# Rounded product triples in the first attention, reordered row norms, and a last feed-forward taken chunk by chunk

## The chip, the cores and the metric

The kernel runs on one core of one Trainium2 chip. The metric is the device time of one execution in microseconds (us). Engines: PE is TensorE, DVE is VectorE, ACT is ScalarE, POOL is GpSimd, SP is the engine that issues most transfers.

## The reference, cut to what matters

The input is 8 sequences of 512 rows of 256 numbers. Four blocks follow one another, each added to its input, each behind a layer normalisation:

```python
x = x + attn0(layernorm(x))   # Q, K = xpos(X @ W_Q), xpos(X @ W_K); V = X @ W_V; one head of 256
                              # softmax(Q K^T) * 0.9**|i-j|, then @ V
x = x + moe(layernorm(x))     # 8 experts, the best one per row, 256 -> 1024 -> 256
x = x + attn1(layernorm(x))   # 16 heads of 16, causal, rotary
x = x + layers(layernorm(x))  # two layers: local attention (8 heads of 64), gated feed-forward 256 -> 2 x 682 -> 256
```

Inside the feed-forward of the layers: `h = h @ w1 + b1; a, g = split(h); x = x + (a * gelu(g)) @ w2 + b2`.

## The kernel before, in words

The kernel is one program with a phase for each block. Each engine has its own instruction list, written out by hand in the order in which it is to run; the engines meet at semaphores (`wait_ge` on one engine, `then_inc` on an instruction of another). An engine executes its list in order, so an instruction that waits holds up everything behind it on that engine. Sequences are worked on in pairs (streams s = 0 and 1), four pairs in all.

**First attention (`phase_attn0`).** Rows lie 128 to a partition set, four tiles `t` a sequence. For each pair VectorE normalises the rows (`first_stats`, `first_norm`, into `xn`), TensorE transposes them (`transposes`, line 337) into PSUM banks 0 and 1 of the stream, ScalarE copies them out (`xnT_out`, line 303) as `xnT`. TensorE then multiplies: `project(s, 0, ..)` is the query, `project(s, 1, ..)` the key (line 353, 4 matmuls of 128x512 for each stream), `values` (line 360, 8 matmul pairs of 128x256). VectorE multiplies by the rotation tables (`rotate`, line 212), GpSimd adds (line 290), then come scores (line 372), `flip` (381), `output` (390) for four query tiles `qt`, with VectorE's `row_max`, `decayed` (223) and `residual` (229). At the end of a pair the residual rows are measured and normalised again (`second_stats`, `second_norm`, line 79 into `prods`), transposed (`second_transposes`, 400) and routed (`route`, 407, matmuls of 8 columns). The end of one pair and the beginning of the next are interleaved: TensorE's order is last outputs, transposes of the next pair, its query product of stream 0, second transposes, query product of stream 1, routing. The operands are full float32, and a 128x512 matmul of these stands in the trace as two records. The small weights and tables are loaded once, through ScalarE's queue (`CONSTS`).

**Second attention (`phase_attn1`).** Here too a pair at a time. `first_norm` adds the experts' gathered rows to the residual rows (line 1009), measures both streams (lines 55, 68, 71 through `row_stats`) and normalises both (line 79). GpSimd raises the variances to the power -1/2 in between (`power_first`, line 915). For the first pair this stands at the start of the phase; for the others VectorE does it for the next pair right after its last row maxima, while the last chunk of heads is still on TensorE, ScalarE and GpSimd. GpSimd's list has `ban_keys` (line 964, the causal mask on the exponentials) for each part of a chunk, and the two `power_first` of the next pair at one fixed point between the last part of chunk 6 and the first part of chunk 7:

```python
if u == UNITS + 5 and pair+1 < PAIRS:
    for s in range(NS):
        power_first(s, pair + 1)
```

TensorE's product of probabilities and values (`output`, line 1290) waits for the mask of its part; scores for the next part (line 1275) stand behind it. At the start of the phase TensorE transposes both streams before it projects the first.

**The layers (`phase_layers`).** Sixteen halves (one sequence in one layer each); the feed-forward of half n - 1 is interleaved with the attention of half n. Its operands are already kept as rounded high and low parts, and `product` issues three matmuls (lines 2122 to 2124). `hidden` makes twelve products (gate and value of six chunks of 128 units) into three PSUM banks; `take_out` copies gates out on ScalarE (line 2030) and values on VectorE (1793); then `gelu` (2037), `gated` (1801), `high` (2042), `low_units` (1807), and `contract` (four row tiles, each six chunks). The last half's feed-forward has no attention beside it: the loops run to `HALVES + 1`, all copies come first, then gelus, gates and splits, and `contract` waits for all six chunks.

## Time and profile before

| | |
|---|---|
| median of 3 runs | 2541.02 us (2537.96 to 2543.17) |
| the profiled execution | 2549.92 us, its span 2548.2 us |
| granted TensorE clock, mean | 0.938 of 2.4 GHz |
| TensorE, VectorE, ScalarE, GpSimd busy | 90%, 61%, 52%, 36% |
| first attention | about 15 to 283 us |
| routing and experts | to about 599 us |
| second attention | about 602 to 1215 us |
| layers | to the end; last store issued at 2544.8 us |

Busy shares are averages over stages with different limits. What a stage is worth is read from that stage's own timeline: which engine waits there, and for whom. The clock is 1.00 at 2.4 GHz and 0.50 at 1.2 GHz.

### The profile page before, as it was taken

What the parts mean: (1) busy time and instruction counts of PE and PEld (TensorE: products, weight loads), DVE (VectorE), ACT (ScalarE), POOL (GpSimd) and SP (SyncE); (2) the same over time, 40 slices, a digit from 0 to 9 for tenths busy, and PEclk for the clock granted to TensorE, in tenths of its full rate; (3) what the DMA queues carried; (4) which work ended last, traced back from release to release, by engine and by line L of the source; (5) the groups of instructions that cost most, each with busy time, mean ns of one, the idle gap of its engine ahead of it and who ended that gap; (6) DMA issues with size and microseconds to landing.
All of it is one profiled execution on the core that took longest, in us unless ns stands there. A gap on an engine that the chain in (4) does not pass through costs nothing.

```text
span 2548.2 us, 45050 instructions
## 1 busy us (share of the span) xinstructions
PE 2288.1 (90%) x15746; PEld 1738.7 (68%) x15746; DVE 1544.3 (61%) x4777; ACT 1312.5 (52%) x3211; POOL 921.1 (36%) x1363
## 2 busy tenths in 40 slices
PE   7999599996788887878699999999999999999997
PEld 4666499995445363544577777777777777777776
DVE  5555522224666747564667677776777776777764
ACT  1112033332655755465555675656755666566662
POOL 2221122212434433332544344333544544434441
PEclk9999699998788988878899999999999999999998
DMA  3222311112002010100200000000001000000000
GB/s 131 100 99 83 129 36 36 36 34 83 18 3 67 3 54 16 34 35 11 88 9 18 18 1 18 17 18 18 35 26 62 26 10 18 26 26 26 1 18 25
DMA packets 75937, 96.39 MB, mean 38 GB/s; under 512 B 6114, under 2 KB 69091, under 8 KB 75459
## 3 DMA queue, kind: packets, MB, share of 16 engines
q1 hardware_dynamic: 70786, 81.89, 9.6%
q0 software_dynamic: 3408, 9.31, 1.3%
q8 instruction: 130, 2.13, 0.3%
q10 hardware_dynamic: 1520, 2.31, 0.3%
q14 instruction: 93, 0.75, 0.1%
HBM read 62.69 MB, written 30.28 MB: 36 GB/s over the span
## 4 chain that ended last, share of the span: by engine, by line
PE 27%; DVE 9%; ACT 8%; issue 5%; POOL 3%; DMA 0%; DVEq 0%; SPq 0%; POOLq 0%; ACTq 0%
PE l_free L2122 4%; PE l_free L2124 3%; PE l_free L2123 3%; PE l_out L2237 3%; PE l_score L2197 2%; POOL l_probs L1632 2%; PE l_turned L2218 2%; DVE l_work L1801 2%; DVE l_probsT L1727 2%; DVE l_u_low L1807 2%; PE l_turned L2122 1%; PE l_turned L2124 1%; PE l_turned L2123 1%; ACT l_probs L2005 1%; PE l_turned L2171 1%
## 5 line engine op out<-in xcount | busy, mean ns | idle before, releaser
L1632 POOL TENSOR_SCALAR l_probs<-l_probs,l_rinv 128x256 f32<-128x256 f32 (+1 forms) x512 | 222.2, 453 | 229.6 <-DVE l_rinv L1787 229.5
L1062 DVE CUSTOM_DVE_ANT_0 c_raw<-cbank,c_later 128x256 f32<-128x256 f32 (+3 forms) x512 | 218.6, 487 | 73.6 <-PE cbank L1249 72.9
L2005 ACT ACTIVATE l_probs<-l_probs,l_nmax 128x256 f32<-128x256 f32 (+1 forms) x512 | 240.0, 474 | 26.0 <-DVE l_nmax L1782 26.0
L1165 ACT ACTIVATE c_cprobsT<-cbank 128x384 f32<-128x384 f32 (+1 forms) x384 | 180.9, 525 | 90.5 <-PE cbank L1275 90.4
L1782 DVE CUSTOM_DVE_ANT_0 l_probs<-l_score,mask,l_inv 128x256 f32<-128x256 f32 (+1 forms) x512 | 200.0, 447 | 28.4 <-PE l_score L2197 27.7
L2122 PE MATMUL l_free<-l_part,l_w_high 128*128 128x512 f32 x384 | 166.1, 432 | 9.6 <-DVE l_probsT L1727 6.5
L2122 PE MATMUL l_free<-l_wqkv_high,l_yT 128*128 128x512 f32 x384 | 159.0, 414 | 1.8 <-DVE l_part L1706 1.8
L1765 DVE COPY l_probsT<-l_turned 128x512 f32<-128x512 f32 (+1 forms) x128 | 79.8, 624 | 132.6 <-PE l_turned L2218 81.8
L964 POOL TENSOR_SCALAR_AFFINE_SELECT c_cprobsT<-c_cprobsT 128x256 f32<-128x256 f32 x256 | 99.3, 410 | 160.5 <-ACT c_cprobsT L1165 158.2
L2123 PE MATMUL l_free<-l_yT,l_w_high 128*128 128x512 f32 x384 | 153.1, 399 | 0.0
L2124 PE MATMUL l_free<-l_part,l_w_low 128*128 128x512 f32 x384 | 152.8, 398 | 0.0
L2123 PE MATMUL l_free<-l_wqkv_low,l_yT 128*128 128x512 f32 x384 | 152.1, 396 | 0.0
L2124 PE MATMUL l_free<-l_wqkv_high,l_part 128*128 128x512 f32 x384 | 152.0, 396 | 0.0
L718 PE MATMUL h_bank<-m_xsT,m_w1s 128*128 128x128 f32 x1248 | 148.5, 278 | 0.3 <-issue 0.3
L718 PEld LDWEIGHTS h_bank<-m_xsT,m_w1s 128*128 128x128 f32 x1248 | 145.2, 195 | 0.8 <-issue 0.7
L643 POOL DMA_INDIRECT m_xs<-xn_d,source x39 | 64.4, 1652 | 217.0 <-PE xT_bank L706 181.5
L2197 PE MATMUL l_score<-l_kT,l_flipped 64*128 64x256 f32 (+1 forms) x1024 | 129.9, 372 | 13.3 <-DVE l_nmax L1782 13.3
L727 PE MATMUL y_bank<-w,m_hT 128*128 x624 | 141.0, 379 | 0.0
L2237 PE MATMUL l_out<-l_probsT,l_v 128*64 128x128 f32 x1792 | 129.2, 284 | 12.6 <-ACT l_oT L2023 12.6
L1275 PE MATMUL cbank<-c_cqT,c_ckT 64*128 64x256 f32 (+2 forms) x512 | 97.3, 413 | 46.5 <-ACT c_cprobsT L1165 39.2
L662 DVE TENSOR_TENSOR m_y<-y_bank,b 128x256 f32<-128x256 f32 x39 | 16.6, 425 | 200.4 <-PE y_bank L727 200.4
L693 ACT ACTIVATE m_hT<-h_bank,m_b1s 128x128 f32<-128x128 f32 x312 | 88.9, 368 | 85.1 <-PE h_bank L718 73.2
(263 smaller groups left out, 5849.9 us busy)
## 6 DMA issues: line engine op xcount, KB each, us to landing
w<-in_W1T SPq DMA_DIRECT2D x8, 1024.0 KB, 7.9
w<-in_W2T SPq DMA_DIRECT2D x8, 1024.0 KB, 11.4
ys_d<-m_y SPq DMA_DIRECT2D x39, 128.0 KB, 1.7
xn_d<-a_prods SPq DMA_DIRECT2D x8, 512.0 KB, 3.1
c_came<-x_d SPq DMA_DIRECT2D x8, 512.0 KB, 5.0
y_d<-c_raw SPq DMA_DIRECT2D x8, 512.0 KB, 3.7
early_rows<-y_d SPq DMA_DIRECT2D x8, 512.0 KB, 3.7
l_came<-y_d SPq DMA_DIRECT2D x8, 512.0 KB, 3.9
```

What stands on the lines that cost most here:

```text
L718: last = pe.matmul(h_bank[2 * (j % 2) + h][:, f, :], w1s[j % 2][:, c, (4 * h + f) * P:(4 * h + f + 1) * P], xsT[:, j % 2, c, :], start=c = ...
L727: last = pe.matmul(y_bank[j % 2][:, 0:D], hT[:, j % 2, f, :], w, start=f == 0, stop=f == FC - 1)
L1062: last = dve.tensor_tensor_reduce(raw[:, CHUNKS - NS + s, h * 2 * P:h * 2 * P + wide], score_place("scores", u, s)[:, h * 2 * P:h * 2 * P ...
L1165: act.activation(probsT[s][:, c % 2, i, k0:k0 + w], turned_place(j, s)[:, 0:w], ACT.Exp).then_inc(probs_ready[s], 1)
L1632: pool.tensor_scalar(a, a, rinv[:, j, r, h:h + 1], 1.0, ALU.mult, ALU.mult).then_inc(normed, 1)
L1782: dve.tensor_tensor_reduce(probs[:, j % 2, r, h, 0:width], score_bank[r][:, 2 * P * h:2 * P * h + width], ban, inv[s][:, w, head:head + 1] ...
L2005: act.activation(a, a, ACT.Exp, bias=nmax[:, j, r, h:h + 1], scale=-1.0, accum_out=rsum[:, j % 2, r, h:h + 1])\
L2122: pe.matmul(out, a[0], b[0], start=start, stop=False)
L2123: pe.matmul(out, a[0], b[1], start=False, stop=False)
L2124: return pe.matmul(out, a[1], b[0], start=False, stop=stop)
L2197: last = pe.matmul(score_bank[half][:, 2 * P * h:2 * P * h + width * P], qT[s][r, p, w * P:(w + 1) * P], kT[s][r, p, k0 * P:(k0 + width) * ...
L2237: last = pe.matmul(out_bank[DH2 * half:DH2 * (half + 1), at:at + P], v[s][:, k0 + k, head:head + DH2], probsT[:, j % 2, half, 2 * h + k, : ...
```

## The change

Four edits. In the first attention the normalised rows and the three weight matrices are kept as a rounded part and a remainder, and every projection matmul becomes three matmuls of parts (low x high, high x high, high x low). ScalarE rounds the weights once and VectorE subtracts; for the rows, ScalarE's copy rounds and VectorE subtracts for every pair (`low_rows`). The remainders lie in the space of the raw values (`paired`). The transposes of the next pair move ahead of the last two outputs in TensorE's list, and VectorE's `low_rows` ahead of its last two residuals. In the second attention `first_norm` is reordered: stream 0 is normalised before stream 1 is measured. In the layers the last half's feed-forward leaves the common loop of VectorE and ScalarE and goes chunk by chunk; `contract` waits for each chunk in its first row tile, in all halves.

```diff
@@ -97,17 +97,24 @@
             return [sem(f"{name}{s}") for s in range(NS)]
-        wq = sb("wq", [P, DC, D])
-        wk = sb("wk", [P, DC, D])
-        wv = sb("wv", [P, DC, D])
+        def paired(name, shape, other, other_shape):
+            offset = -(-nc.sbuf_base // 32) * 32
+            sb(f"{name}_space", other_shape)
+            return nc.alloc_sbuf_tensor_at(f"a_{name}", shape, F32, offset=offset), nc.alloc_sbuf_tensor_at(f"a_{other}", other_shape, F32R, offset=offset)
+        weights = [paired(f"w{n}", [P, DC, D], f"w{n}_low", [P, DC, D]) for n in "qkv"]
+        wq, wk, wv = (raw for raw, _ in weights)
+        w_high = [sb(f"w{n}_high", [P, DC, D], F32R) for n in "qkv"]
+        w_split = [[low, high] for (_, low), high in zip(weights, w_high)]
         wr = sb("wr", [P, DC, EXPERTS])
...
         rows_of = [stream("rows", [P, NT, D]), stream("other_rows", [P, NT, D])]
-        xn = stream("xn", [P, NT, D])
-        xnT = stream("xnT", [P, DC, L])
+        xn, xnT_low = zip(*[paired(f"xn{s}", [P, NT, D], f"xnT_low{s}", [P, DC, L]) for s in range(NS)])
+        xnT = stream("xnT", [P, DC, L], F32R)
         qT, kT = stream("qT", [P, DC, L]), stream("kT", [P, DC, L])
@@ -129,6 +136,7 @@
         var2_ready, rstd2_ready, x2_ready, x2T_psum, x2T_ready = (sem2(n) for n in ("var2_ready", "rstd2_ready", "x2_ready", "x2T_psum", "x2T_ready"))
         xn_ready, xnT_psum, xnT_ready = sem2("xn_ready"), sem2("xnT_psum"), sem2("xnT_ready")
+        xnT_split, w_rounded, w_ready = sem2("xnT_split"), sem("w_rounded"), sem("w_ready")
         qk_psum, qk_mults, qk_ready = sem2("qk_psum"), sem2("qk_mults"), sem2("qk_ready")
@@ -195,6 +203,22 @@
                 dve.wait_ge(consts_in, 16 * len(CONSTS))
+                def low_rows(s, pair):
+                    dve.wait_ge(xnT_psum[s], pair * DC + DC)
+                    for c in range(DC):
+                        dve.wait_ge(xnT_ready[s], pair * DC + c + 1)
+                        dve.tensor_tensor(xnT_low[s][:, c, :], bank[s][c][:], xnT[s][:, c, :].bitcast(F32), ALU.subtract).then_inc(xnT_split[s], 1)
+                def low_weights(k):
+                    dve.wait_ge(w_rounded, k + 1)
+                    dve.tensor_tensor(w_split[k][0][:], weights[k][0][:], w_high[k][:].bitcast(F32), ALU.subtract).then_inc(w_ready, 1)
+                low_rows(0, 0)
+                low_weights(0)
+                low_rows(1, 0)
+                low_weights(1)
+                low_weights(2)
                 for pair in range(PAIRS):
@@ -247,6 +271,9 @@
                             if qt:
                                 decayed(s, qt - 1)
+                        if qt == NT and pair + 1 < PAIRS:
+                            for s in range(NS):
+                                low_rows(s, pair + 1)
                         for s in range(NS):
@@ -304,8 +331,12 @@
                 for dst, src in CONSTS:
                     act.dma_start(dst[:], src).then_inc(consts_in, 16)
-                for s in range(NS):
-                    xnT_out(s, 0)
+                xnT_out(0, 0)
+                act.wait_ge(consts_in, 16 * len(CONSTS))
+                act.activation(w_high[0][:], wq[:], ACT.Copy).then_inc(w_rounded, 1)
+                xnT_out(1, 0)
+                for raw, high in ((wk, w_high[1]), (wv, w_high[2])):
+                    act.activation(high[:], raw[:], ACT.Copy).then_inc(w_rounded, 1)
                 for pair in range(PAIRS):
@@ -329,6 +360,12 @@
             @block.tensor
             def _(pe):
+                def product(out, a, b, start, stop):
+                    pe.matmul(out, a[0], b[1], start=start, stop=False)
+                    pe.matmul(out, a[1], b[1], start=False, stop=False)
+                    return pe.matmul(out, a[1], b[0], start=False, stop=stop)
                 def transposes(s, pair):
@@ -344,21 +381,26 @@
                     def project(s, i, trip):
                         if i == 0:
-                            pe.wait_ge(xnT_ready[s], trip * DC + DC)
+                            pe.wait_ge(xnT_split[s], trip * DC + DC)
                         elif trip:
                             pe.wait_ge(logits_read[s], trip)
-                        wp = (wq, wk)[i][:].rearrange("p c (n two) -> p c two n", two=2)
+                        if trip == 0:
+                            pe.wait_ge(w_ready, i + 1)
+                        low, high = (w[:].rearrange("p c (n two) -> p c two n", two=2) for w in w_split[i])
                         for j in range(2):
                             for c in range(DC):
-                                last = pe.matmul(bank[s][2 * i + j][:], wp[:, c, j, :], xnT[s][:, c, :], start=c == 0, stop=c == DC - 1)
+                                last = product(bank[s][2 * i + j][:], [low[:, c, j, :], high[:, c, j, :]],
+                                               [xnT_low[s][:, c, :], xnT[s][:, c, :]], c == 0, c == DC - 1)
                         last.then_inc(qk_psum[s], 1)
                     def values(s):
                         pe.wait_ge(qk_mults[s], pair * 8 + 4)
+                        if pair == 0:
+                            pe.wait_ge(w_ready, 3)
                         for t in range(NT):
                             for c in range(DC):
-                                last = pe.matmul(bank[s][t // 2][:, (t % 2) * D:(t % 2 + 1) * D], xnT[s][:, c, t * P:(t + 1) * P],
-                                                 wv[:, c, :], start=c == 0, stop=c == DC - 1)
+                                last = product(bank[s][t // 2][:, (t % 2) * D:(t % 2 + 1) * D], [a[s][:, c, t * P:(t + 1) * P] for a in (xnT_low, xnT)],
+                                               [w[:, c, :] for w in w_split[2]], c == 0, c == DC - 1)
                             if t % 2:
@@ -421,12 +463,12 @@
                             if qt:
                                 flip(s, qt - 1)
+                        if qt == NT and pair + 1 < PAIRS:
+                            for s in range(NS):
+                                transposes(s, pair + 1)
                         for s in range(NS):
                             if qt:
                                 output(s, qt - 1)
-                    if pair + 1 < PAIRS:
-                        for s in range(NS):
-                            transposes(s, pair + 1)
                     if pair + 1 < PAIRS:
@@ -1002,17 +1044,27 @@
                     def first_norm(trip):
                         rows = rows_of[trip % 2]
-                        for s in range(NS):
+                        def whole_rows(s):
                             if trip:
...
                             dve.wait_ge(y_in[s], trip * (16 * NT) + 16 * NT)
                             dve.tensor_tensor(rows[s][:], came[s][:], rows[s][:], ALU.add).then_inc(x2_ready[s], 1)
+                        def row_measure(s):
                             dve.wait_ge(x2_ready[s], trip + 1)
                             row_stats(dve, chain, var_ready[s], lambda t: [rows[s][:, t, :]], stats[s], mv[s], ve[s])
-                        for s in range(NS):
+                        def row_norm(s):
                             for ins in normalised_rows(dve, rstd_ready[s], trip + 1, lambda t: [rows[s][:, t, :]], mv[s], rstd[s],
                                                        lambda t: [xn[s][:, t, :]]):
                                 ins.then_inc(xn_ready[s], 1)
+                        whole_rows(0)
+                        row_measure(0)
+                        whole_rows(1)
+                        row_norm(0)
+                        row_measure(1)
+                        row_norm(1)
@@ -1792,10 +1844,13 @@
                     dve.tensor_copy(uT[s][:, c, :], free_bank[k % 3][:]).then_inc(a_out[s], 1)
-                def gated(n, c):
+                def gated(n, c, alone=False):
                     s, pair, layer, _ = place(n)
                     if c == 0:
                         dve.wait_ge(b1_in, 16 * (layer + 1))
+                    if alone:
+                        dve.wait_ge(a_out[s], pair * UC + c + 1)
+                    elif c == 0:
                         dve.wait_ge(a_out[s], pair * UC + UC)
@@ -1863,7 +1918,7 @@
                 invert(0, 0)
                 rotations(0, lambda: None)
-                for n in range(HALVES + 1):
+                for n in range(HALVES):
                     att, ffn, more = n < HALVES, n > 0, n + 1 < HALVES
@@ -1930,6 +1985,14 @@
                     elif att:
                         low_rows(n)
+                for c in range(UC):
+                    take_out(HALVES - 1, 2 * c + 1)
+                    gated(HALVES - 1, c, alone=True)
+                    if c:
+                        low_units(HALVES - 1, c - 1)
+                low_units(HALVES - 1, UC - 1)
+                for tile in range(NT):
+                    add_rows(HALVES - 1, tile)
@@ -2029,10 +2092,13 @@
                     act.activation(gate[s][:, c, :], free_bank[k % 3][:], ACT.Copy).then_inc(g_out[s], 1)
-                def gelu(n, c):
+                def gelu(n, c, alone=False):
                     s, pair, layer, _ = place(n)
                     if c == 0:
                         act.wait_ge(b1_in, 16 * (layer + 1))
+                    if alone:
+                        act.wait_ge(g_out[s], pair * UC + c + 1)
+                    elif c == 0:
                         act.wait_ge(g_out[s], pair * UC + UC)
@@ -2064,7 +2130,7 @@
                 first_rotation(0)
                 rotations(0, lambda: None)
-                for n in range(HALVES + 1):
+                for n in range(HALVES):
                     att, ffn, more = n < HALVES, n > 0, n + 1 < HALVES
@@ -2114,6 +2180,12 @@
                     elif att:
                         high_rows(n)
+                for c in range(UC):
+                    take_out(HALVES - 1, 2 * c)
+                    gelu(HALVES - 1, c, alone=True)
+                    if c:
+                        high(HALVES - 1, c - 1)
+                high(HALVES - 1, UC - 1)
@@ -2293,11 +2365,12 @@
                     if first == 0:
                         pe.wait_ge(w2_split, layer + 1)
-                        pe.wait_ge(u_ready[s], pair * UC + UC)
                     for t in range(first, end):
...
                             pe.wait_ge(y2_ready[s], pair * NT + t - 1)
                         for c in range(UC):
+                            if t == 0:
+                                pe.wait_ge(u_ready[s], pair * UC + c + 1)
                             last = product(turned_bank[t % 2][:, 0:D], [a[:, c, t * P:(t + 1) * P] for a in (u_high[s], u_low[s])],
...
```

## Rows read from the trace of the kernel before

**Rows 1.** The page, busy us (share of the span) and instructions of each engine
```profile
PE 2288.1 (90%) x15746; PEld 1738.7 (68%) x15746; DVE 1544.3 (61%) x4777; ACT 1312.5 (52%) x3211; POOL 921.1 (36%) x1363
```

**Rows 2.** PE's timeline at a joint: start us, us, engine, line [idle before]
```profile
69.25 3.72 PE L390 MATMUL bank<-a_v,a_probsT 128*128 128x256 f32 x16 [1.66 <-DVE a_probsT L223]
72.81 1.91 PE L337 MATMUL bank<-ident,a_xn 128*128 128x128 f32 x16
74.59 3.71 PE L353 MATMUL bank<-a_xnT,a_wq 128*128 128x512 f32 x8
78.13 2.85 PE L400 MATMUL bank<-ident,a_prods 128*128 128x128 f32 x16
80.82 3.60 PE L353 MATMUL bank<-a_xnT,a_wq 128*128 128x512 f32 x8
84.26 4.16 PE L407 MATMUL bank<-a_wr,a_qT 128*128 128x8 f32 x32
88.27 9.96 PE L353 MATMUL bank<-a_xnT,a_wk 128*128 128x512 f32 x16
98.07 7.07 PE L360 MATMUL bank<-a_wv,a_xnT 128*128 128x256 f32 x32
```

**Rows 3.** VectorE's timeline at the same joint
```profile
77.33 2.83 DVE L79 TENSOR_SCALAR a_prods<-a_rows,a_mv,a_rstd 128x256 f32<-128x256 f32 x8
...
88.56 4.88 DVE L212 TENSOR_TENSOR a_prods<-bank,a_xpos 128x512 f32<-128x512 f32 x8
```

**Rows 4.** Stretches: length, busy us by engine, granted clock, DMA share, GB/s
```profile
88.30:93.00 4.70, 4.70 (x7) 2.12 (x8) 4.54 (x9) 0.00 (x0) 3.07 (x3) 0.50 1.03 393
```

**Rows 5.** PE's timeline, rounded products in the layers
```profile
1523.41 0.39 PE L2123 MATMUL l_free<-l_wqkv_low,l_yT 128*128 128x512 f32 x1
...
1524.80 0.39 PE L2123 MATMUL l_free<-l_wqkv_low,l_yT 128*128 128x512 f32 x1
```

**Rows 6.** VectorE's timeline, second attention's row norms
```profile
619.10 2.83 DVE L79 TENSOR_SCALAR c_came<-c_cx,c_cmv,c_crstd 128x256 f32<-128x256 f32 x8
...
734.47 1.40 DVE L55 BATCH_NORM_STATS2 c_cstats<-c_yrow 128x6 f32<-128x256 f32 x4
...
739.12 2.86 DVE L79 TENSOR_SCALAR c_came<-c_yrow,c_cmv,c_crstd 128x256 f32<-128x256 f32 x8 [2.63 <-POOL c_crstd L915]
```

**Rows 7.** GpSimd's timeline, second attention
```profile
616.10 1.95 POOL L915 TENSOR_TENSOR c_crstd<-c_cve,minus_half 128x4 f32<-128x4 f32 x1 [3.72 <-DVE c_cve L71]
...
738.03 2.18 POOL L915 TENSOR_TENSOR c_crstd<-c_cve,minus_half 128x4 f32<-128x4 f32 x2
...
740.05 0.81 POOL L964 TENSOR_SCALAR_AFFINE_SELECT c_cprobsT<-c_cprobsT 128x256 f32<-128x256 f32 x2
```

**Rows 8.** PE's timeline, second attention
```profile
623.23 1.88 PE L1204 MATMUL cbank<-c_wqkv,c_cprobsT 128*128 128x512 f32 x4
...
742.47 1.93 PE L1290 MATMUL cbank<-c_cprobsT,c_cv 128*32 128x512 f32 x8
```

**Rows 9.** PE's timeline at the end of the kernel
```profile
2524.00 0.40 PE L2124 MATMUL l_free<-l_part,l_w_low 128*128 128x512 f32 x1
...
2533.36 0.55 PE L2122 MATMUL l_turned<-l_w_high,l_u_high 128*128 128x256 f32 x1 [8.96 <-DVE l_u_low L1807]
...
2538.21 0.29 PE L2124 MATMUL l_turned<-l_w_high,l_u_low 128*128 128x256 f32 x1
...
2543.97 0.28 PE L2124 MATMUL l_turned<-l_w_high,l_u_low 128*128 128x256 f32 x1
```

**Rows 10.** VectorE's timeline at the end of the kernel
```profile
2524.44 0.69 DVE L1793 COPY l_work<-l_free 128x512 f32<-128x512 f32 x1 [2.15 <-PE l_free L2124]
...
2525.22 1.41 DVE L1801 SCALAR_TENSOR_TENSOR l_work<-l_work,l_b,l_flipped 128x512 f32<-128x512 f32 x2
...
2531.74 1.47 DVE L1807 TENSOR_TENSOR l_u_low<-l_work,l_u_high 128x512 fp32r<-128x512 f32 x2
```

**Rows 11.** ScalarE's timeline at the end of the kernel
```profile
2526.00 0.63 ACT L2042 ACTIVATE l_u_high<-l_work 128x512 fp32r<-128x512 f32 x1 [0.96 <-DVE l_work L1801]
```

## The prediction

> **What bounds the kernel now.** I read the busy table first: TensorE is busy 90% of the span [rows 1], so I looked for the three places the diff touches and asked of each which wait ends last there, in the timelines of each engine, then in the clock's table.
>
> In the first attention, at the joint between two pairs of sequences, TensorE runs without a gap except once: 1.66 us before the last outputs, for the decayed probabilities [rows 2]. The reader should follow the order there: last outputs, transposes of the next rows, query product of stream 0, second transposes, query product of stream 1, routing, key products, value products. The second transposes wait for VectorE's normalised rows [rows 3], and at present the two steps ahead of them (5.3 us) cover that. So TensorE is the bound, but with VectorE's chain just behind it.
>
> In the second attention the next pair's rows are normalised while the last chunk of the present pair is still under way; VectorE has time there, while GpSimd is what the chunk waits on [rows 6, 7, 8]. At the end of the kernel TensorE stands idle for 8.96 us between the last hidden product and the last contraction [rows 9].
>
> **Products of parts.** A full-width 128x512 matmul shows as two records, issued every 0.43 us: 8 records from 80.82 to 84.26 are 4 matmuls of 0.86 us [rows 2]. Rounded operands run elsewhere in this kernel: six products from 1523.41 to 1524.80, 0.232 us each [rows 5]; with 256 columns 48 from 2538.21 to 2543.97, 0.12 us each [rows 9]. Three products are thus 0.70 us against 0.86, or 0.36 against 0.43 for the values (16 matmuls in 6.9 us from 98.07 [rows 2]). One query or key product (4 matmuls) gains 0.66 us, the values of one stream (8) 0.57; a pair 4 x 0.66 + 2 x 0.57 = 3.8 us, four pairs 15.1 us of TensorE work.
>
> The rows show that three products cost 81% of one full-width matmul [rows 2, 5]. The Trainium skill, FP8 and Floating Point Precision, section TensorE Precision Notes, has true FP32 take four passes through the array, so three would be 75%. By the rule a pair would gain 5.2 us and four 20.7; by the rows 15.1, which I use.
>
> **First pair.** The weights must now be rounded by ScalarE (0.63 us for 128x512, [rows 11]) and subtracted by VectorE (0.69, nearest row: the low units of [rows 10]) before the first query product. Part hides behind the second stream's transposes; I take 1.1 us late, between 0 and 1.4. Key and value weights follow while TensorE multiplies. Gain 3.8 - 1.1 = 2.7 us.
>
> **Each of the three joints.** The transposes (1.8 us from 72.81 to 74.59 [rows 2]) move into the 1.66 us idle stretch, so they cost nothing there and the outputs stay where they are. VectorE gets four subtractions of 128x512 ahead of its last residuals, about 0.6 us each (its 128x512 products from accumulators run 0.61 apart, [rows 3]); they lie in the time in which it waits for the outputs, ending about when the second output lands; I take no delay, at worst 0.5 us. So the normalised rows still come from 77.33 on [rows 3]. TensorE now ends the query product of stream 0 at 72.8 + 2.8 = 75.6 and must wait for the first normalised tile at about 77.7: the 1.8 us moved and the 0.66 us gained turn into a wait of 2.1 us, and the second transposes end at about 80.7 instead of 80.82. After that it gains 0.66 (query), 1.32 (keys), 1.14 (values): with the 0.1, 3.2 us. Behind the keys stand VectorE's rotations, 0.61 us each (8 in 4.88, [rows 3]): 16 of them, 9.8 us, and GpSimd's sums follow; keys and values then take 11.3 us, so TensorE remains last by about 1.5 us.
>
> The clock takes part of this. After routing, whose matmuls are 8 columns wide, the granted clock is 0.50 [rows 4], and the key products take 9.8 us (88.27 to 98.07) instead of 6.9 [rows 2]: 2.9 us lost to one slow stretch. The new wait plus slow-paced transposes (75.6 to 80.7) is another such thin stretch, ahead of the query product and routing. I take half of that loss, 1.4 us a joint, between 0 and 2.9. Gain 1.8 a joint, 5.3 in three. First attention: 8.0 us.
>
> **Second attention, the edit that costs.** VectorE now normalises stream 0 before it measures stream 1. But GpSimd's program is unchanged: its two power operations stand one behind the other, and behind them the masking of the last chunk. At 738.03 it does both in 2.18 us and masks at 740.05 [rows 7]. After the change the first power ends at 739.1, VectorE normalises stream 0 (half of 2.86 us, from 739.12), then measures stream 1 (statistics 1.40 us, aggregation and epsilon together 0.6 more; [rows 6]), which ends at about 742.6; the second power ends at 743.7, both masks at 744.6. TensorE wants them for the product at 742.47 [rows 8], and the scores behind it in program order, ScalarE's exponentials and the chunk's remaining sums wait in turn. About 2.1 us here; the other two pairs repeat the pattern with slightly less, so 5.9 us in three. Bounds: 0 if somebody else were late anyway, 3 x 3.6 if the whole wait of GpSimd counted.
>
> At the start of this stage the order matters as well. Today stream 0 is normalised at 619.10, both streams in 2.83 us, to 621.9 [rows 6], TensorE starts projecting at 623.23 [rows 8]. The first power runs 616.10 to 618.05 [rows 7]. After: stream 0 normalised 618.1 to 619.5, stream 1 measured to 621.6, second power (1.1) to 622.8, stream 1 normalised to 624.2. TensorE transposes both streams before any projection, so it starts 2.3 us later (1 to 3.5). Nothing is gained by the earlier stream 0. Sum of the stage: 8.2 us lost.
>
> **Last feed-forward by chunks.** Today all twelve hidden products are copied out, then six gelus, gates and splits run in series: last hidden product at 2524.00, first contraction at 2533.36, last at 2543.97 [rows 9]. After, only the last chunk is left: copy from 2524.44 to 2525.13, gate 0.70, rounding 0.63, subtraction 0.70 (with small handovers) to 2527.4 [rows 10, 11]. The first tile's earlier chunks are contracted meanwhile; behind 2527.4 stand 3 + 54 products of 0.12 us, 6.8 us: end at 2534.3 against 2544.1, 9.8 us. Per chunk VectorE now has 2.1 us and ScalarE 1.9 of work against TensorE's 2.8 (12 products of 0.232), so the hidden products are not slowed. Part of the gain is the clock: the first 22 contraction products ran 0.21 apart after the idle stretch. If a fall remains, it costs up to 2.3. I take 9.6.
>
> Contraction in the earlier fifteen halves may also start by chunk, but the idle time in front of it is the tail's 8.96 [rows 9] and nothing else, so no gain.
>
> **Sum.** -8.0 + 8.2 - 9.6 = -9.4 us. The profiled execution took 2549.92 us (span 2548.2), 0.35% above the median 2541.02; the same difference taken off the median gives about 2532 us, 0.37% faster. A change under about 0.2% (5 us) cannot be told from none here.
>
> **Rivals.**
> A. As summed, 2532 (2528 to 2536). Chance 0.53.
> B. The second attention loses nothing because a later wait absorbs GpSimd's lateness: 2524. For it: TensorE waits in this chunk for ScalarE too. Against: the mask sits in TensorE's program order, so what follows can only move with it. 0.12.
> C. The clock falls at every joint and in the tail: the joints give 0.3 each, the tail 7.5: 2.7 + 0.9 + 7.5 - 8.2 = 2.9, so 2538. For: the slow stretch after routing [rows 4]. Against: the 1.66 us gap did not lower it. 0.17. This is what the Trainium skill (TensorE: Matmul & The Clock Gate, section What's actually happening) would have: throttled is the default, activity releases it. The rows after routing agree.
> D. The joints lose nothing to the clock: 4.2 more, 2528. 0.10.
> E. Slower: the query and key weights are read with a stride of two elements as the stationary side. The load must fit in 0.232 us now, not 0.43. If these products stayed at 0.43 us apart, three cost 1.29 instead of 0.70, 64 times: +38 us, 2570. From about 0.31 us apart the whole is slower than before by 0.2%. Against: the strided loads are hidden today in records as long. 0.05.
> F. Three products take three quarters of a full-width matmul, 0.645 us: 1.4 us more in the first pair, 1.1 at each joint, 2527. Against: the 0.232 of [rows 5]. 0.03. It is the pass count quoted above.
>
> Faster by over 0.2%: 0.45 of A, all of B, D and F, 0.01 of C, 0.71; within: 0.24; slower: 0.05. Range 2524 to 2541, which leaves out E and the edges.
>
> **What the changed profile would show.** Product records of the first attention 0.232 apart; a wait of about 2 us before the second transposes at each joint; the query product of stream 1 partly at clock 0.50; in the second attention a wait of TensorE on GpSimd's mask, about 2 us, three times, with GpSimd idle between its powers; the first projection there 2 us later after the experts; the tail's idle stretch down from 8.96 to about 1.5. The prediction is wrong if the mask is not waited for, if the joints gain their full 3.2, or if strided rounded weights load slowly.

## The result, and the profile after

The changed kernel takes 2531.26 us (median of 16 runs, 2528.35 to 2540.36) against 2542.38 for the kernel before in the same jobs (16 runs, 2537.96 to 2545.22): ratio 0.9962, 95% interval 0.9954 to 0.9970. That is 11.1 us by the medians and 9.7 by the ratio; the forecast was 2532.0, a sum of -9.4. One of the 12 runs of `moved_alone` below took 3747.93 us at a mean granted clock of 0.554, apart from all others; its median and ratio are those of the other eleven.

The two profiles alone would mislead. The profiled execution after took 2531.52 us (span 2529.8), like its median; that of before took 2549.92, 7.5 us above its own. The profile pair thus shows 18.4 us gained where the medians show 11.1. Where those 7 us sit is the main thing the experiments had to find.

The page of after, busy us and instructions of each engine. TensorE is 20 us less busy than in [rows 1]:
```profile
PE 2267.8 (90%) x15874; PEld 1748.3 (69%) x15874; DVE 1555.9 (62%) x4796; ACT 1315.7 (52%) x3214; POOL 922.6 (36%) x1363
```

**First attention.** TensorE's timeline at the first joint after the change, which answers to [rows 2] (start us, us, engine, line, idle before):
```profile
65.08 1.99 PE L374 MATMUL bank<-ident,a_xn 128*128 128x128 f32 x16
66.90 3.72 PE L432 MATMUL bank<-a_v,a_probsT 128*128 128x256 f32 x16
70.27 0.58 PE L365 MATMUL bank<-a_xnT,a_wq_low 128*128 128x512 f32 x1
...
75.54 3.10 PE L442 MATMUL bank<-ident,a_prods 128*128 128x128 f32 x16 [2.12 <-DVE a_prods L79]
78.39 0.48 PE L365 MATMUL bank<-a_xnT,a_wq_low 128*128 128x512 f32 x1
...
81.28 3.63 PE L449 MATMUL bank<-a_wr,a_qT 128*128 128x8 f32 x32
84.77 0.49 PE L365 MATMUL bank<-a_xnT,a_wk_low 128*128 128x512 f32 x1
...
91.31 0.39 PE L365 MATMUL bank<-a_xnT,a_wk_low 128*128 128x512 f32 x1
92.01 0.28 PE L365 MATMUL bank<-a_wv_high,a_xnT_low 128*128 128x256 f32 x1
```
The moved transposes fill the old idle stretch, the outputs follow without a gap, and a wait of 2.12 us stands ahead of the second transposes; the same row has 2.12 and 2.11 us in the other two joints. There the transposes behind the wait take longer, 3.91 us in the second joint:
```profile
135.77 3.91 PE L442 MATMUL bank<-ident,a_prods 128*128 128x128 f32 x16 [2.12 <-DVE a_prods L79]
```
Three products are 0.70 us (the last key product from 91.31 to the first value product at 92.01), the strided weights included. VectorE's timeline there:
```profile
67.36 2.47 DVE L210 TENSOR_TENSOR a_xnT_low<-bank,a_xnT 128x512 fp32r<-128x512 f32 x4
...
70.73 0.48 DVE L253 SCALAR_TENSOR_TENSOR a_rows<-bank,a_rinv,a_rows 128x256 f32<-128x256 f32 x1 [0.24 <-PE bank L432]
...
74.98 2.83 DVE L79 TENSOR_SCALAR a_prods<-a_rows,a_mv,a_rstd 128x256 f32<-128x256 f32 x8
```
The four subtractions end before the second output lands: VectorE still waits 0.24 us for it ahead of its second residual. Its normalised rows come at 74.98 against 77.33 [rows 3]: 2.35 us earlier, which is the first pair's gain. Two stretches with their granted clock (length, busy by engine, clock, DMA share, GB/s), one behind the first joint's routing, one at the second joint's transposes behind the wait:
```profile
85.50:88.50 3.00, 3.00 (x9) 2.33 (x8) 3.00 (x6) 0.00 (x0) 2.07 (x2) 0.50 1.02 411
136.50:139.50 3.00, 3.00 (x15) 2.86 (x16) 1.47 (x5) 1.79 (x3) 0.13 (x1) 0.50 0.64 221
```
In the first joint of after, TensorE is slow for 3.3 us, in the others twice for 3.4 us; in the profile of before it was slow for 6.7 us at each joint [rows 4].

**Second attention.** GpSimd at the first chunk end after the change, which answers to [rows 7]:
```profile
725.34 1.05 POOL L957 TENSOR_TENSOR c_crstd<-c_cve,minus_half 128x4 f32<-128x4 f32 x1
729.83 1.01 POOL L957 TENSOR_TENSOR c_crstd<-c_cve,minus_half 128x4 f32<-128x4 f32 x1 [3.44 <-DVE c_cve L71]
730.80 1.64 POOL L1006 TENSOR_SCALAR_AFFINE_SELECT c_cprobsT<-c_cprobsT 128x256 f32<-128x256 f32 x4
```
TensorE at that chunk end, and at the start of the stage [rows 8]:
```profile
603.04 2.29 PE L1245 MATMUL cbank<-ident,c_came 128*128 128x128 f32 x8 [19.68 <-DVE c_came L79]
607.48 2.30 PE L1245 MATMUL cbank<-ident,c_came 128*128 128x128 f32 x8 [2.14 <-DVE c_came L79]
609.57 2.51 PE L1256 MATMUL cbank<-c_wqkv,c_cprobsT 128*128 128x512 f32 x4
...
731.72 1.93 PE L1342 MATMUL cbank<-c_cprobsT,c_cv 128*32 128x512 f32 x8 [2.73 <-POOL c_cprobsT L1006]
```
GpSimd stands idle for 3.44 us between its two powers, with the masks behind it, and TensorE waits 2.73 us for them. At the start, stream 0 is transposed early, and TensorE then waits 2.14 us for stream 1.

**The end of the kernel**, which answers to [rows 9]; TensorE's timeline:
```profile
2515.41 0.40 PE L2196 MATMUL l_free<-l_part,l_w_low 128*128 128x512 f32 x1
2515.65 0.28 PE L2194 MATMUL l_turned<-l_w_high,l_u_high 128*128 128x256 f32 x1
...
2517.98 0.39 PE L2194 MATMUL l_turned<-l_w_high,l_u_high 128*128 128x256 f32 x1 [0.74 <-DVE l_u_low L1862]
...
2518.77 0.39 PE L2194 MATMUL l_turned<-l_w_high,l_u_high 128*128 128x256 f32 x1 [0.16 <-DVE l_u_low L1862]
...
2525.59 0.27 PE L2196 MATMUL l_turned<-l_w_high,l_u_low 128*128 128x256 f32 x1
```
Idle time is 0.90 us instead of 8.96, the products stand 0.12 us apart but for the two behind the waits, and from the last hidden product to the last contraction it takes 10.18 us instead of 19.97.

### The profile page after: what moved, and what is told of

Its sections match the earlier page's. It is cut to its first block, busy times and chain, and to the rows that moved or that the text cites. A ratio compares the mean times of both kernels' runs of the same rounds, so it can differ in the third digit from the quotient of the medians.

```text
span 2529.8 us, 45343 instructions
## 1 busy us (share of the span) xinstructions
PE 2267.8 (90%) x15874; PEld 1748.3 (69%) x15874; DVE 1555.9 (62%) x4796; ACT 1315.7 (52%) x3214; POOL 922.6 (36%) x1363
## 4 chain that ended last, share of the span: by engine, by line
PE 27%; DVE 9%; ACT 8%; issue 5%; POOL 3%; DMA 0%; SPq 0%; DVEq 0%; POOLq 0%; ACTq 0%
PE l_free L2194 4%; PE l_free L2196 4%; PE l_free L2195 3%; PE l_out L2309 3%; PE l_score L2269 2%; POOL l_probs L1684 2%; PE l_turned L2290 2%; DVE l_probsT L1779 2%; DVE l_work L1856 2%; PE l_turned L2194 1%; PE l_turned L2196 1%; PE l_turned L2195 1%; DVE l_u_low L1862 1%; ACT l_probs L2068 1%; PE l_turned L2243 1%
```

## The experiments

Ratios are to the kernel before in the same job, with a 95% interval. The kernel before had medians of 2542.38, 2541.88, 2541.13 and 2540.47 us in the four jobs, so where runs of different jobs are compared, what the ratios give (of 2542 us) stands beside the difference of the medians.

**The parts one by one.** The first attention alone: the edits of products, splits and transposes of the diff in the kernel before.

```diff
-  pe.matmul(bank[s][2*i+j][:], wp[:, c, j, :], xnT[s][:, c, :], ...)
+  product(bank[s][2*i+j][:], [low[:, c, j, :], high[:, c, j, :]], [xnT_low[s][:, c, :], xnT[s][:, c, :]], ...)
...
+  if qt == NT and pair + 1 < PAIRS:
+      for s in range(NS): transposes(s, pair + 1)
```

> The kernel before with the edits of the first attention only. Theory 1 (the profile pair read as it stands): the part gains the whole 15.1 us of TensorE work saved and nothing is lost to the clock, so about 2527 us, ratio 0.994. Theory 2 (as predicted): a wait of 2.1 us at each joint and lost clock leave 8.0 us, so about 2534 us, ratio 0.9969; the 7 us between the two would then lie in the one profiled execution of the kernel before, which stood 7.5 us above the median. In both, the wait before the second transposes is 2.1 us at each joint.

Measured: 2534.23 us (10 runs), ratio 0.9969 (0.9957 to 0.9981), 7.6 us less. Theory 2 holds.

The last feed-forward alone:

```diff
+  for c in range(UC):
+      take_out(HALVES - 1, 2 * c + 1)
+      gated(HALVES - 1, c, alone=True)
+      if c: low_units(HALVES - 1, c - 1)
```

> The kernel before with the last feed-forward by chunks only. As predicted: the idle stretch of 8.96 us shrinks to about 1 and the time falls by 9.6 to 9.8 us, ratio 0.9962. Rival: the tail's clock falls with the thinner work and 7.5 us are left, ratio 0.997. A second reading of the kernel before's first attention comes with it: if its score products of the four pairs start again at 39.8, 105.0, 170.1 and 235.3 us, the profiled execution of before was no exception in that stage.

Measured: 2531.39 us (8 runs), ratio 0.9957 (0.9942 to 0.9971), 10.5 us less. What TensorE waited for in its last 40 us (total, times, longest):
```profile
PE l_turned L2142 <- DVE l_u_low L1810: 0.9, 2, 0.7
```
The second reading of before's first attention is the find: here its score products start at 40.98, 104.47, 166.26 and 228.06 us, so two of three joints are 3.35 us shorter than in the first profile, and the other 1.7.

The new order of normalisation alone, and the whole change without it (the edit in the names of the change; the kernel before has these steps written out in two loops):

```diff
-  for s in range(NS): whole_rows(s); row_measure(s)
-  for s in range(NS): row_norm(s)
+  whole_rows(0); row_measure(0); whole_rows(1)
+  row_norm(0); row_measure(1); row_norm(1)
```

> The kernel before with the second attention's new order of normalisation only. As predicted: slower by 8.2 us, ratio 1.0032, with TensorE waiting 2.7 us instead of 0.8 for GpSimd's masks at three chunk ends, and the first projection 2.3 us later after the experts. Rival: a later wait absorbs it, ratio 1.000.

Measured: 2552.90 us (6 runs), ratio 1.0044 (1.0029 to 1.0060), 11.0 us more. The mechanism holds; the size came out larger, with the predicted 8.2 just inside the interval (7.4 to 15.2 us). What TensorE waited for at the masks in this stage (604 to 1204 us: total, times, longest), in the kernel before:
```profile
PE cbank L1290 <- POOL c_cprobsT L964: 3.0, 4, 0.8
```
in this run:
```profile
PE cbank L1300 <- POOL c_cprobsT L964: 8.0, 7, 1.7
```
and in the changed kernel:
```profile
PE cbank L1342 <- POOL c_cprobsT L1006: 9.1, 7, 2.7
```
The wait grew by only 5.0 us here. From the first projection to the layers' first transposes the stage takes 606.9 us in this profile, 598.8 in the changed kernel's and 594.4 in that of the kernel before. What the waits don't cover goes along with the clock. This run, in the second pair of the stage:
```profile
798.50:820.00 21.50, 12.47 (x63) 8.16 (x62) 13.99 (x64) 5.88 (x12) 9.28 (x13) 0.50 0.17 50
820.00:833.00 13.00, 11.83 (x58) 5.38 (x58) 7.55 (x35) 7.18 (x15) 3.75 (x12) 0.51 0.01 2
```
The changed kernel in the second pair:
```profile
791.50:819.50 28.00, 19.22 (x90) 10.79 (x92) 17.60 (x77) 10.06 (x20) 11.33 (x19) 0.51 0.14 39
820.00:833.00 13.00, 10.68 (x110) 5.44 (x108) 11.01 (x56) 9.95 (x22) 5.54 (x17) 1.00 0.01 3
```
The kernel before at the same place:
```profile
804.50:831.00 26.50, 18.57 (x87) 10.24 (x87) 17.32 (x76) 8.31 (x16) 9.95 (x16) 0.50 0.14 41
```
The same slow stretch lasts 34.5 us here, 28.0 in the changed kernel and some 27 in the kernel before, in each of three pairs: the clock came back that much later. That the reordering does this is argued from one profile and not isolated: in `tail_alone`, with the old order, one pair of four has such a stretch too (0.50 from 649.50 to 683.00 us).

> The changed kernel with the second attention's old order of normalisation. As predicted: 8.2 us faster than the changed kernel, about 2523 us, ratio 0.9930. Rival: no gain over the changed kernel, 2531 us, ratio 0.9962.

Measured: 2524.74 us (6 runs), ratio 0.9931 (0.9916 to 0.9947): faster than the changed kernel by 6.5 us in the medians and 7.9 in the ratios (0.9962 against 0.9931). The reordering thus costs 6.5 to 7.9 us in this company, near the predicted 8.2, and 11.0 alone. The intervals of these ratios reach up to 4 us to either side, so the times alone don't tell the 11.0 from the 8.2.

**Is the first profile of before the rule?** The kernel before, without an edit, profiled again:

> The kernel before once more, for another profile of its joints. If the slow stretches at the joints differ from one execution to the next, a pair's length (first score product to the next pair's) is again one of 61.8 us (no slow stretch), 63.5 (one of 3.3 us) or 65.1 (one of 6.7 us); if the first profile showed the rule, all three are 65.1.

Measured: one run of 2536.68 us, with the score products of the four pairs at:
```profile
41.42 1.45 PE L372 MATMUL bank<-a_kT,a_qT 128*128 128x512 f32 x3
...
104.91 1.45 PE L372 MATMUL bank<-a_kT,a_qT 128*128 128x512 f32 x3
...
166.70 1.45 PE L372 MATMUL bank<-a_kT,a_qT 128*128 128x512 f32 x3
...
228.49 1.45 PE L372 MATMUL bank<-a_kT,a_qT 128*128 128x512 f32 x3
```
Lengths 63.49, 61.79, 61.79. The key and value products of the second joint, which in the first profile stood at 0.50 for 6.7 us, had the full clock:
```profile
151.00:163.00 12.00, 12.00 (x49) 7.90 (x49) 9.96 (x18) 0.60 (x1) 8.51 (x7) 1.00 0.74 276
```
Four profiles each of the old and the new first attention (the old in the kernel before, tail_alone, norm_alone and before_again; the new in the changed kernel, attention_alone, norm_back and power_late) give these lengths of a pair, first score product to the next pair's:

```
old  65.16 65.15 65.13 | 63.49 61.79 61.80 | 63.49 61.80 63.48 | 63.49 61.79 61.79   mean 63.20
new  60.23 61.09 61.27 | 61.36 61.40 61.41 | 61.46 61.46 61.44 | 61.34 61.38 61.40   mean 61.27
```
The old joint takes 61.8 us at full clock, one slow stretch adds 1.7 and the long one 3.35. The first profile of before had the long one three times: 3 x (65.15 - 63.20) = 5.9 us above the mean, which contains it, while its first score product came 0.9 us early (39.82 against 40.7). As an estimate, 5.0 of its 7.5 us above the median thus lie there. Other stages differ between executions as well: with the old order, the second attention's stage above took 590.8 us in before_again and 596.9 in tail_alone. The new joint is nearly always slow twice.

**Products without the move, and the move without the products.** In the first, TensorE's transposes stay behind the last outputs, and VectorE's subtractions stand behind its last residuals (against the changed kernel):

```diff
+  for s in range(NS):
+      if qt: residual(s, qt - 1)
   if qt == NT and pair + 1 < PAIRS:
       for s in range(NS): low_rows(s, pair + 1)
-  for s in range(NS):
-      if qt: residual(s, qt - 1)
```

> The kernel before with the products of rounded parts in the first attention, and the next rows still transposed behind the last outputs; VectorE's four subtractions stand behind its last residuals. By the prediction's terms: the normalised rows come about 2.4 us later at each joint, so of 3.1 us of work saved there 1.1 remain, with the first pair 6 us at full clock, and less by what the clock takes: 2536 to 2539 us, ratio 0.9975 to 0.999. Rival: the move of the transposes is worth nothing, then as the first attention's part as a whole, 2534 us, ratio 0.9969.

Measured: 2542.42 us (12 runs), ratio 1.0003 (0.9992 to 1.0013). Both expectations missed: no gain shows. VectorE and TensorE at its first joint:
```profile
74.21 2.48 DVE L210 TENSOR_TENSOR a_xnT_low<-bank,a_xnT 128x512 fp32r<-128x512 f32 x4 [0.58 <-ACT a_xnT L330]
...
80.46 2.83 DVE L79 TENSOR_SCALAR a_prods<-a_rows,a_mv,a_rstd 128x256 f32<-128x256 f32 x8
```
```profile
69.31 3.72 PE L432 MATMUL bank<-a_v,a_probsT 128*128 128x256 f32 x16 [1.66 <-DVE a_probsT L247]
...
81.01 3.10 PE L442 MATMUL bank<-ident,a_prods 128*128 128x128 f32 x16 [2.39 <-DVE a_prods L79]
```
The subtractions now stand in the chain to the second transposes, whose rows come 3.1 us later than in [rows 3] (80.46 against 77.33), and the old wait of 1.66 us is there too. Joints of 63.28, 64.28 and 64.38 us, two with two slow stretches: at full clock some 61 us (64.3 less 2 x 1.7, an estimate), 0.9 below the old 61.8 as expected, and the clock takes it.

The move alone is the one hunk of TensorE's order:

```diff
+  if qt == NT and pair + 1 < PAIRS:
+      for s in range(NS): transposes(s, pair + 1)
   for s in range(NS): if qt: output(s, qt - 1)
-  if pair + 1 < PAIRS:
-      for s in range(NS): transposes(s, pair + 1)
```

> The kernel before with the next rows' transposes ahead of the last outputs and nothing else. By the prediction's terms: 0.1 us gained at each joint, and a wait of about 1.5 us ahead of the second transposes in place of the one ahead of the outputs; what the wait costs in clock is all that is left. If it brings half a slow stretch a joint, 1.4 us each, the time rises by 4 us, ratio 1.0016. Rival: the clock doesn't care, 2542 us, ratio 1.000.

Measured: 2544.83 us (median of 11 runs), ratio 1.0012 (1.0002 to 1.0022), 3 us slower. The wait is as expected:
```profile
78.92 3.10 PE L400 MATMUL bank<-ident,a_prods 128*128 128x128 f32 x16 [1.48 <-DVE a_prods L79]
```
Joints 2 and 3 take 64.6 and 64.8 us, slow once at the second transposes and once behind the routing. Alone the two halves bring +0.8 and +3 us, together -7.6: the products need the move to hide VectorE's subtractions, the move alone only exchanges the wait of 1.66 us for one of 1.48, behind which the clock fell in two of three joints.

**GpSimd's program order**, in the changed kernel:

```diff
   if u == UNITS + 5 and pair + 1 < PAIRS:
-      for s in range(NS): power_first(s, pair + 1)
+      power_first(0, pair + 1)
...
+  if pair + 1 < PAIRS: power_first(1, pair + 1)
   for s in range(NS): power_second(s)
```

> The changed kernel with GpSimd's second power operation behind the last chunk's masks. If GpSimd's program order is what costs at the chunk ends, TensorE's wait for the masks falls from 2.73 to under 1 us at each of three and 5.9 us come back; the start of the stage keeps its loss: 2525 us, ratio 0.9935. Rival: VectorE's longer order of its own is what costs, the time stays at 2531 us, ratio 0.9962.

Measured: 2527.38 us (6 runs), ratio 0.9940 (0.9927 to 0.9953), 3.9 us less than the changed kernel in the medians, 5.6 in the ratios. GpSimd masks between its powers, and TensorE's waits at the masks are those of before:
```profile
730.11 1.05 POOL L957 TENSOR_TENSOR c_crstd<-c_cve,minus_half 128x4 f32<-128x4 f32 x1
732.14 0.89 POOL L1006 TENSOR_SCALAR_AFFINE_SELECT c_cprobsT<-c_cprobsT 128x256 f32<-128x256 f32 x2 [0.98 <-ACT c_cprobsT L1218]
...
740.98 1.01 POOL L957 TENSOR_TENSOR c_crstd<-c_cve,minus_half 128x4 f32<-128x4 f32 x1
```
```profile
PE cbank L1343 <- POOL c_cprobsT L1006: 3.0, 4, 0.8
```
So the block was GpSimd's order. Of 6.1 us of wait removed, 3.9 to 5.6 reach the end; to the 2524.74 of the old order 2.6 are left (2.3 in the ratios), which fits the later start of the stage with its wait of 2.14 us.

**Filling the new wait.** On the change with the old order of normalisation, the query product of stream 1 is cut in two:

```diff
+  project(1, 0, pair + 1, (0,))
   second_transposes(0); second_transposes(1)
-  project(1, 0, pair + 1)
+  project(1, 0, pair + 1, (1,))
```

> The changed kernel with the second attention's old order of normalisation (2524.7 us), and the query product of stream 1 cut in two halves of 1.4 us, one ahead of the second transposes and one behind them. The wait of 2.1 us at each joint falls to 0.7, 4.2 us less in three: 2520.5 us, ratio 0.9915. If the wait is also what lowers the clock ahead of the query product (slow for 3.3 us at the second transposes in most joints seen so far), 1.6 us a joint come on top: 2516 us, ratio 0.990. Rival: the routing then waits for ScalarE's copies and the 2.1 us return there: 2525 us, ratio 0.9931.

Measured: 2521.14 us (5 runs, 2515.09 to 2521.58), ratio 0.9911 (0.9897 to 0.9926). The wait is 0.72 us and the routing follows without one. The joints take 57.29, 60.42 and 58.84 us, slow in none, one long and one short stretch. Neither stands at the transposes, which take 3.10 us in all three joints; here the second and the third:
```profile
133.49 3.10 PE L443 MATMUL bank<-ident,a_prods 128*128 128x128 f32 x16 [0.72 <-DVE a_prods L79]
193.91 3.10 PE L443 MATMUL bank<-ident,a_prods 128*128 128x128 f32 x16 [0.71 <-DVE a_prods L79]
```
The slow stretches begin at 140.0 and 201.5 us, behind the beginning of the routing (137.83 and 198.25), as in the kernel before. The clock ahead of the query product thus came back as well, and the fall behind the routing stays. The 2520.5 expected for the wait alone is met by the median; two of the five runs (2515.09 and 2518.04) lie nearer to the 2516 expected with the clock.

Then both powers behind the masks, and three quarters of the query product ahead of the transposes:

```diff
-  if u == UNITS + 5 and pair + 1 < PAIRS:
-      for s in range(NS): power_first(s, pair + 1)
...
+  if pair + 1 < PAIRS:
+      for s in range(NS): power_first(s, pair + 1)
```

> As query_split (2521.1 us), with both of GpSimd's power operations of the next rows behind the last chunk's masks. If TensorE's remaining wait for the masks (0.8 us at each of three chunk ends) is GpSimd's order too, it falls to about nothing: 2.3 us less, 2519 us, ratio 0.990. Rival: ScalarE's exponentials come at the same moment and take its place, 2521 us.

Measured: 2519.76 us (5 runs, 2514.88 to 2520.10), ratio 0.9906 (0.9890 to 0.9922), not told apart from query_split. The waits at the masks stay at 3.0 us in 4:
```profile
PE cbank L1335 <- POOL c_cprobsT L1009: 3.0, 4, 0.8
```
So the 0.8 us that before also had is not the powers' doing. It belongs to the mask of the chunk's last part, ahead of which GpSimd stands idle until ScalarE's exponentials come, as the rival had it:
```profile
729.25 1.49 POOL L1009 TENSOR_SCALAR_AFFINE_SELECT c_cprobsT<-c_cprobsT 128x256 f32<-128x256 f32 x4 [3.26 <-ACT c_cprobsT L1210]
```
No run changes ScalarE's part, so what would shorten it is not shown.

```diff
-  project(1, 0, pair + 1, (0,))
+  project(1, 0, pair + 1, ((0, 0), (0, 1), (1, 0)))
   second_transposes(0); second_transposes(1)
-  project(1, 0, pair + 1, (1,))
+  project(1, 0, pair + 1, ((1, 1),))
```

> As powers_behind, with three quarters of the query product of stream 1 (2.1 us) ahead of the second transposes and one behind. The wait of 0.7 us left at each joint goes: 2.1 us less than powers_behind, 2517 us, ratio 0.989. Rival: the routing waits for ScalarE's copies of the turned rows instead, nothing gained.

Measured: 2516.13 us (4 runs, 2515.35 to 2517.91), ratio 0.9902 (0.9884 to 0.9919). The wait is gone and the routing stands behind the last product:
```profile
76.17 3.10 PE L442 MATMUL bank<-ident,a_prods 128*128 128x128 f32 x16
...
79.81 3.63 PE L449 MATMUL bank<-a_wr,a_qT 128*128 128x8 f32 x32
```
It is the fastest version: 24.3 us under the kernel before in its job, and 8.6 us under norm_back of another job, whose runs (2522.15 to 2526.73) don't touch its own. Against powers_behind the intervals overlap.

## Why the prediction was right, and where not

The forecast of 2532.0 met 2531.26, and as case A: no rival took over. Its steps:

- **Products of parts.** Right: 0.70 us for three, 0.233 apart, in the strided query and key products too. Rivals E and F are out.
- **First pair.** -2.7 forecast; the first score product starts at 38.3 us on average over the four new profiles (37.2 to 39.4) against 40.7 in the old ones (39.8 to 41.4): -2.4. In products_alone, with the same first pair, it came at 39.89, so the size is rough.
- **Joints, without the clock.** Right: wait of 2.1 forecast, 2.12 measured, subtractions hidden. A joint of the new kind at full clock is some 58.7 us (an estimate: the undisturbed joint of query_split, 57.29, plus the 1.4 us of wait it saves), 3.1 below the old 61.8, against 3.2 forecast.
- **Joints, the clock.** The difference was right, its footing wrong. I read the 2.9 us lost behind the routing in [rows 2, 4] as a loss at every joint of every run, and set 1.4 more on top. Over twelve joints the old order loses 1.4 (63.20 - 61.80) and the new 2.6 (61.27 - 58.7, an estimate): 1.2 more. A joint thus gains 1.9 (forecast 1.8), or 1.3 if the first profile is left out (62.55 - 61.27), the part 7.6 by the medians (8.0). Rival D (nothing lost to the clock) is out. The place was one step off: the slow stretch ahead of the routing lies on the second transposes and ends with the first record of stream 1's query product, where the prediction had that product slow. But the step as put would have a new joint of 65.1 - 1.8 = 63.3 us, where every profile has 60.2 to 61.5. It came out because the profiled execution's surplus over the median was taken off the whole, and that surplus sat mostly in these joints: two errors cancelled, which is luck.
- **Second attention.** The mechanism was right in place, time and cause: GpSimd idle between its powers, the masks behind, TensorE's wait 2.73 us. Its waits at the masks grew by 6.1 us, against 5.9 forecast. At the end of the kernel the edit cost 3.9 us for the chunk ends and 2.6 for the start by the medians (6.5), 5.6 and 2.3 by the ratios (7.9), against 5.9 and 2.3 forecast (8.2); the runs don't tell these apart. Alone the edit costs 11.0; longer slow stretches in its one profile are the likely rest, not shown by a run of their own. Rival B (nothing lost) is out.
- **Tail.** -9.6 forecast, -10.5 by the run alone, -9.8 by the profiles. The idle stretch is 0.9, not 1.5 us, and no clock falls there, which ends rival C; its 0.3 us a joint is out as well.
- **Sum.** Measured alone, the parts are -7.6, +11.0 and -10.5, -7.1 together, against -11.1 for the whole; with 6.5 in place of 11.0 they are -11.6. Each part's interval reaches 3 to 4 us to either side, so these 4 us are hardly clear of the noise; if they are real, the profiles put them into the second attention (606.9 us against 598.8), where the slow stretches differ.

That GpSimd does its instructions in the order of its program is also what the Trainium skill says (PSUM — Partial Sum Buffer, section Engine vs sequencer instructions: ScalarE, VectorE and GpSimd queues are strict FIFO). The trace agrees: moving one instruction behind the masks took TensorE's waits from 9.1 to 3.0 us.

## What to carry to other kernels

Before you price a clock loss from one profile, profile the kernel again: in two executions of the same first attention the last pair's scores began 7.2 us apart (235.26 and 228.06 us), and a difference of two single profiles showed 15.2 us where the runs show 7.6. When an operation is reordered on one engine, look at what stands behind its partner in the other engine's program: an early stream 0 helped nobody, as TensorE's first projection waits for stream 1 all the same. Splitting and moving belong together: the split lengthens another engine's chain, and only the move hides it; what wait is then left can be filled by cutting the next independent product.

## What the runs showed of the hardware

The granted clock at the same place of the same program was 0.50 for 6.7 us in one execution of the kernel before and 1.00 in another; an old joint had none, one short or one long slow stretch (61.8, 63.5, 65.15 us). The Trainium skill (TensorE: Matmul & The Clock Gate, section What's actually happening) says that the gate's watch doesn't start anew with the kernel, so that the transition varies from run to run; these profiles agree. Ahead of the second transposes stood a wait of 1.5 to 2.4 us in the 18 joints of six profiles (after, attention_alone, norm_back, power_late, moved_alone, products_alone), and the clock fell within those transposes in 15 of them; with a wait of 0.7 us or none (query_split, powers_behind, three_quarters) it did so in 0 of 9 joints. Slow stretches also came at a place without any idle time, behind the routing with its 8-column products, in old and new joints alike, and in the second attention a slow stretch of some 27 us in the kernel before was one of 34.5 in the run with the reordering alone, a length that one pair of tail_alone had as well. Why the stretch behind the routing comes in one execution and not in another was not settled.
